# Softplus as one ScalarE function in a Mamba block

### What does this kernel compute?

```python
xn = layernorm(x) * (1 + scale) + shift
x_in, z = split(xn @ in_proj_w.T)
u = silu(causal_conv4(x_in) + conv_b)
dt_r, B, C = split(u @ x_proj_w.T, [64, 80])
dt = softplus(dt_r @ dt_proj_w.T + dt_proj_b)
A = -exp(A_log)
# for each t:
h = h * exp(dt_t[:, :, None] * A) + (dt_t * u_t)[:, :, None] * B_t[:, None, :]
y_t = einsum('bdn,bn->bd', h, C_t)
# after it:
out = x + gate * (((y + u * D_param) * silu(z)) @ out_proj_w.T)
```

### What was edited?

Softplus becomes one ScalarE function. In the first batch it reads each bank and writes dt. In the other batches ScalarE copies the four banks into dt, loads the softplus table, runs the function in place over all four chunks (128x2048), and loads the exp table again. The three-step form, its buffer and the add on VectorE are gone. The dtu products on GpSimd move from front + 33.4, 34.9, 39.6 and 41.1 to front + 43.2, 44.7, 46.2 and 47.7. `a_exp` and `a_neg` move to the start of the kernel, with an exp and a silu table load around them, and the exp table is loaded by another set's name.

```diff
@@ first_prologue
+            put(-99, "act", "exp_table", 0, 0)
+            put(-98.9, "act", "a_exp")
+            put(-98.8, "act", "silu_table", 0, 0)
+            put(-95.9, "dve", "a_neg")
...
-            put(-79, "act", "exp_table", 0, 0)
-            put(-78.9, "act", "a_exp")
-            put(-78.1, "dve", "a_neg")
+            put(-79, "act", "softplus_table", 0, 0)
+            put(-74.55, "act", "exp_table", 0, 0)
...
-                put_stage(on_pe, 2 + c, "dt", c, 0, (("act", 0.4), ("dve", 1)))
-                put(on_pe + 0.4, "act", "soft", c, 0)
+                put_stage(on_pe, 2 + c, "dt", c, 0, (("act", 0.4),))
                 put(on_pe + 1, "dve", "dtu", c, 0)
@@ prologue(front, b)
                 on_pe = front + (29.5, 31, 35.7, 37.2)[c]
-                put_stage(on_pe, c % 2, "dt", c, b, (("act", 2), ("dve", 3 if c % 2 else 4)))
-                if c % 2:
-                    put(on_pe + 2.01, "act", "soft", c - 1, b)
-                put(on_pe + 3.9, "pool", "dtu", c, b)
+                put_stage(on_pe, c % 2, "dt", c, b)
+                put(front + 43.2 + 1.5 * c, "pool", "dtu", c, b)
                 put(front + 56.7 + c, "dve", "du", c, b)
+            soft = front + 39.3
+            put(soft, "act", "softplus_table", 0, b)
+            put(soft + 0.1, "act", "softplus", 0, b)
+            put(soft + 0.2, "act", "exp_table", 0, b)
@@ gpsimd, dtu
-                    pool.wait_ge(dt_ready, nth("dt", c, b))
+                    pool.wait_ge(dt_ready, C * (b + 1))
@@ scalar
-                    nc.scalar.preload_act_table_set("silu_and_others" if kind == "silu_table" else "natural_log_exp_and_others")
+                    nc.scalar.preload_act_table_set("silu_and_others")
...
+                if kind == "softplus_table":
+                    nc.scalar.preload_act_table_set("softplus")
+                    return
+                if kind == "exp_table":
+                    nc.scalar.preload_act_table_set("exp_and_others")
+                    return
-                if kind == "soft":
...
-                    nc.scalar.activation(both, both, ACT.Exp, scale=-1.0).then_inc(exp_ready, width)
-                    act.wait_ge(exp_ready, i + width)
-                    nc.scalar.activation(both, both, ACT.Ln, bias=1.0).then_inc(sp_ready, width)
+                if kind == "softplus":
+                    act.wait_ge(taken["dt"], C * b)
+                    nc.scalar.activation(dt[:, b % 2], dt[:, b % 2], ACT.Softplus).then_inc(dt_ready, C)
                     return
...
-                    nc.scalar.activation(soft[:, i % SOFT, :], ps[:], ACT.Abs).then_inc(abs_ready, 1)
+                    if b == 0:
+                        nc.scalar.activation(dt[:, 0, j, :], ps[:], ACT.Softplus).then_inc(dt_ready, 1)
+                    else:
...
+                        nc.scalar.copy(dt[:, b % 2, j, :], ps[:]).then_inc(taken["dt"], 1)
@@ vector
-                    nc.vector.scalar_tensor_tensor(dt[:, b % 2, j, :], ps[:], 0.0, soft[:, i % SOFT, :], ALU.max,
-                                                   ALU.add).then_inc(dt_ready, 1)
```

More of the change, by code:

```diff
@@ L45, in mamba_block @@
     DVE_V = (0, 0, 0, 0, 0, 0, 0, 4, 0, 4, 0, 0, 4, 0, 3, 0)
-    SOFT = 4
     WARM_UP = 22
@@ L87, in mamba_block @@
         bc = sb("bc", [P, T])
-        soft = sb("soft", [P, SOFT, T])
         dt = sb("dt", [P, 2, C, T])
@@ L137, in mamba_block @@
         taken = {k: sem(f"{k}_taken") for k in KINDS}
-        dt_ready = taken["dt"]
         rank_ready = sem("rank_ready")
@@ L146, in mamba_block @@
         u_ready = sem("u_ready")
-        abs_ready = sem("abs_ready")
-        exp_ready = sem("exp_ready")
-        sp_ready = sem("sp_ready")
+        dt_ready = sem("dt_ready")
         dtu_ready = sem("dtu_ready")
@@ L186, in put_stage @@
                 put(pos + lag, engine, kind, j, b)
-        def soft_width(b):
-            return 2 if b else 1
         def first_dbu_at(c):
@@ L352, in nth, with dt_read @@
             return b * KINDS[kind] + j + 1
+        def dt_read(c, b):
+            return (dt_ready, c + 1) if b == 0 else (taken["dt"], (b - 1) * C + c + 1)
         def unit_no(b, n, c):
@@ L494, in stage @@
                         pe.wait_ge(dbu_first, C)
+                    elif was[0] == "dt":
+                        pe.wait_ge(*dt_read(was[1], was[2]))
                     else:
@@ L607, in stage @@
                 if kind == "a_exp":
+                    act.wait_ge(loaded_vec, 16)
                     nc.scalar.activation(a_exp[:], vec[:, at["a_log"]:at["a_log"] + C * N], ACT.Exp).then_inc(a_exp_ready, 1)
                     return
-                if kind in ("silu_table", "exp_table"):
-                    nc.scalar.preload_act_table_set("silu_and_others" if kind == "silu_table" else "natural_log_exp_and_others")
+                if kind == "silu_table":
+                    nc.scalar.preload_act_table_set("silu_and_others")
                     return
-                if kind == "soft":
[L615 to L618, removed]
-                    nc.scalar.activation(both, both, ACT.Exp, scale=-1.0).then_inc(exp_ready, width)
-                    act.wait_ge(exp_ready, i + width)
-                    nc.scalar.activation(both, both, ACT.Ln, bias=1.0).then_inc(sp_ready, width)
+                if kind == "softplus_table":
[7 more added lines that the diff above has]
+                    nc.scalar.activation(dt[:, b % 2], dt[:, b % 2], ACT.Softplus).then_inc(dt_ready, C)
                     return
@@ L651, in stage @@
                 elif kind == "dt":
-                    i = b * C + j
-                    if i >= SOFT:
-                        act.wait_ge(dt_ready, i - SOFT + 1)
-                    nc.scalar.activation(soft[:, i % SOFT, :], ps[:], ACT.Abs).then_inc(abs_ready, 1)
+                    if b == 0:
+                        nc.scalar.activation(dt[:, 0, j, :], ps[:], ACT.Softplus).then_inc(dt_ready, 1)
+                    else:
+                        if b >= 2 and j == 0:
+                            act.wait_ge(da_ready, unit_no(b - 2, N - 1, C - 1) + 1)
+                            act.wait_ge(dtu_ready, nth("dt", C - 1, b - 2))
+                        nc.scalar.copy(dt[:, b % 2, j, :], ps[:]).then_inc(taken["dt"], 1)
                 elif kind == "bct":
@@ L683, in _ @@
                     if n == 0:
-                        act.wait_ge(dt_ready, nth("dt", c, b))
+                        act.wait_ge(dt_ready, c + 1 if b == 0 else C * (b + 1))
                     if i >= RA:
@@ L762, in stage @@
                                                    ALU.mult, ALU.add).then_inc(taken["in"] if delay == TAPS - 1 else conv_step, 1)
[L763 to L768, removed]
-                    nc.vector.scalar_tensor_tensor(dt[:, b % 2, j, :], ps[:], 0.0, soft[:, i % SOFT, :], ALU.max,
-                                                   ALU.add).then_inc(dt_ready, 1)
                 elif kind == "dtu":
-                    dve.wait_ge(dt_ready, nth("dt", j, b))
+                    dve.wait_ge(dt_ready, j + 1)
                     nc.vector.tensor_tensor(dtu[:, j, :], dt[:, b % 2, j, :], u[:, j, :], ALU.mult).then_inc(dtu_ready, 1)
```

### What does the profiler show before the change?

The page is one execution under the profiler, slowest core; times in us unless marked ns, Lnnn a source line. Parts: engine busy times, 40 slices in busy tenths (PEclk is TensorE's granted clock), DMA queues, the critical chain, the costliest instruction groups (busy, mean ns, idle before and its releaser), DMA issues.

```text
span 470.3 us, 7640 instructions
## 1 busy us (share of the span) xinstructions
PE 413.9 (88%) x2600; PEld 309.5 (66%) x2600; DVE 415.9 (88%) x493; ACT 375.1 (80%) x583; POOL 353.4 (75%) x280
## 2 busy tenths in 40 slices
PE   7999598998785988998899898998899899989797
PEld 7536476576674866676676675676776796766573
DVE  3677989799999899699999999699999998997992
ACT  1466888899895799799996699799998799796941
POOL 1000576699998767699998777589999899897990
PEclk9795899999998899999999999999999999999999
DMA  8504011031111101011021311110112411310001
GB/s 265 169 24 160 17 30 45 24 94 45 47 45 45 44 26 45 24 47 47 27 64 53 105 46 37 33 47 27 42 47 79 118 49 48 135 46 23 1 0 46
DMA packets 16260, 27.22 MB, mean 58 GB/s; under 512 B 1757, under 2 KB 5469, under 8 KB 16222
## 3 DMA queue, kind: packets, MB, share of 16 engines
q1 hardware_dynamic: 16222, 26.74, 17.9%
HBM read 24.51 MB, written 2.23 MB: 57 GB/s over the span
## 4 chain that ended last, share of the span: by engine, by line
PE 35%; DVE 30%; ACT 19%; issue 10%; POOL 3%; DMA 1%; DVEq 0%; SPq 0%; ACTq 0%; POOLq 0%
DVE h L805 20%; PE dbu_ps L570 9%; ACT d_a L687 8%; PE y_ps L589 8%; ACT v_buf L378 5%; PE work_ps L510 5%; PE work_ps L542 4%; DVE u L761 3%; POOL prod L460 3%; DVE v_buf L380 2%; ACT soft L619 2%; PE work_ps L516 2%; ACT soft L656 1%; DMA v_buf<-in_ada_w 1%; DVE yg L815 1%
## 5 line engine op out<-in xcount | busy, mean ns | idle before, releaser
L460 POOL TENSOR_TENSOR prod<-h,c_rep 128x512 f32<-128x512 f32 x256 | 332.6, 1325 | 92.6 <-DVE h L805 69.5
L805 DVE TENSOR_TENSOR_SCAN h<-d_a,dbu_ps 128x512 f32<-128x512 f32 x252 | 294.2, 1203 | 24.6 <-PE dbu_ps L570 22.9
L570 PE MATMUL dbu_ps<-ident,v_buf 128*128 128x128 f32 x1008 | 159.8, 282 | 42.2 <-DVE h L805 35.8
L687 ACT ACTIVATE d_a<-dt,a_neg 128x512 f32<-128x512 f32 x256 | 179.4, 716 | 4.9 <-DVE h L805 4.7
L570 PEld LDWEIGHTS dbu_ps<-ident,v_buf 128*128 128x128 f32 x1008 | 112.9, 142 | 71.7 <-DVE h L805 50.4
L589 PE MATMUL y_ps<-ident,prod 128*128 128x128 f32 x1024 | 155.0, 275 | 0.0
L589 PEld LDWEIGHTS y_ps<-ident,prod 128*128 128x128 f32 x1024 | 123.9, 142 | 43.2 <-issue 38.5
L378 ACT ACTIVATE v_buf<-dtu_rows,bc_rows 128x512 f32<-128x512 f32 x188 | 134.0, 713 | 1.7 <-DVE h L805 0.8
L380 DVE TENSOR_SCALAR v_buf<-dtu_rows,bc_rows 128x512 f32<-128x512 f32 x64 | 34.5, 543 | 0.0
L510 PE MATMUL work_ps<-w_z,xn 128*128 128x512 f32 x64 | 31.1, 598 | 1.3 <-DVE u L761 1.3
L542 PE MATMUL work_ps<-yg_cols,w_out 128*128 128x512 f32 x64 | 31.6, 593 | 0.0
(11 more groups left out here) (81 smaller groups left out, 298.9 us busy)
## 6 DMA issues: line engine op xcount, KB each, us to landing
c_rep<-c_dram SPq DMA_DIRECT2D x64, 256.0 KB, 3.2
x_sb<-in_x_rows SPq DMA_DIRECT2D x4, 512.0 KB, 4.0
xt_sb<-in_x_cols SPq DMA_DIRECT2D x4, 512.0 KB, 3.8
out_cols<-o_sb SPq DMA_DIRECT2D x8, 256.0 KB, 2.1
v_buf<-in_ada_w SPq DMA_DIRECT2D x3, 512.0 KB, 7.1
w_x<-in_in_x_w SPq DMA_DIRECT2D x1, 512.0 KB, 7.3
w_z<-in_in_z_w SPq DMA_DIRECT2D x1, 512.0 KB, 8.7
w_out<-in_out_w SPq DMA_DIRECT2D x1, 512.0 KB, 9.6
```

Source lines behind the costliest of these rows:

```text
L460: nc.gpsimd.tensor_tensor(prod[:, i % RP, :], h[:, i % RH, :], c_rep[:, s % RC, :], ALU.mult).then_inc(prod_ready, 1)
L570: last = nc.tensor.transpose(dbu_ps[i % 2][:, k * P:(k + 1) * P], v_buf[:, v_slot(b * N + n), k, c * P:(c + 1) * P], ident[:])
L687: nc.scalar.activation(d_a[:, i % RA, :], dt[:, b % 2, c, :], ACT.Exp, scale=a_neg[:, c * N + n:c * N + n + 1]).then_inc(da_ready, 1)
L805: nc.vector.tensor_tensor_scan(h[:, i % RH, :], d_a[:, i % RA, :], dbu, 0.0, ALU.mult, ALU.add).then_inc(scan_done, 1)
```

### What were the times without the change?

| | |
|---|---|
| median of 3 runs | 472.72 us |
| span of the profiled execution (one execution) | 470.3 us |
| PE busy | 413.9 us (88%) |
| DVE (VectorE) busy | 415.9 us (88%) |
| ACT (ScalarE) busy | 375.1 us (80%) |
| POOL (GpSimd) busy | 353.4 us (75%) |
| chain that ended last, share by engine | PE 35%, DVE 30%, ACT 19%, issue 10%, POOL 3% |
| dt add on VectorE (L769) x16 | 670 ns in the later batches, 692 in the first |
| scan on VectorE (L805) x252 | 294.2 us, mean 1203 ns |
| product on GpSimd (L460) x256 | 332.6 us, mean 1325 ns |

### Faster or slower?

Change in run time: +3.8%.

The kernel after takes 490.55 us (median of 4 runs, 487.64 to 491.50) against 471.88 us (4 runs, 468.12 to 473.15): ratio 1.0385, 95% interval 1.0319 to 1.0450. It is slower by about 18 us; the prediction was 470 us, range 463 to 477.

What follows compares the result with a forecast made beforehand. No engine alone bounds it: first-batch scans wait for ScalarE's serial softplus, later batches follow ScalarE's dt work with GpSimd right behind. 472.7 - 1.4 (first batch) - 1.5 (three later batches) = about 470 us, 8 in 10 between 463 and 477.

Steps and rivals of the forecast that it cites:

- The late dtu products: Later batches, GpSimd: bunched dtu products delay TensorE's transposes and later dbu tiles, costing half the batch's gain; net -0.5 us each.
- That halving: Later batches: the delay from bunched dtu products was put at half of what the batch gained, leaving -0.5 us in each.
- The rival in the prediction: Later batches: bunched dtu work stalls TensorE in full, 3.6 us a batch, giving 482 us; slower by over 1%: 0.20.
- ScalarE ahead by 1.2 us a batch: Later batches' softplus: ScalarE's work about even at +0.2 us, some 1.4 us of waits gone, so near 1.2 us ahead.
- The 1.4 us of waits: Later batches, ScalarE: some 1.4 us of waits inside the split softplus chain were to go.
- VectorE without its adds: Later batches: VectorE loses four adds of 0.67 us, 2.7 us, hidden where ScalarE is last.
- The first batch: First scan, after TensorE's last dt bank: softplus from the bank starts it near 43.2 us, not 44.65, saving about 1.4 us.
- the part that was reckoned: First batch, from TensorE's last dt bank (40.40 us) to the first scan (44.65): about 1.4 us saved.

### Why was the prediction wrong?

The main cause: the change moved the four dtu products of each later batch on GpSimd so far back that TensorE, whose queue is in order, stood 5.67 to 5.69 us in front of the first transpose of dtu in each of three batches, and VectorE's scans 6.99 to 7.01 us behind that. With the products put at front + 39.5 to 42.5 and nothing else altered, the changed kernel took 474.37 us in place of 490.55 (ratio to before 1.0028 in place of 1.0385). With the products moved late in the kernel before, and its old softplus kept, it took 491.42 us (1.0387). The late products cost 1.0385 - 1.0028 = 3.57%, 16.9 us.

Point by point:

- **The late dtu products: mechanism right, size wrong.** The prediction said that the bunched products would hold up TensorE's transposes and the dbu tiles behind them, and then booked this at about half of the 1.2 us that ScalarE was thought to gain, some 0.7 us, which left the batch at -0.5 us. That halving is the step that failed; nothing in the rows stood behind it. Measured: 5.7 us of wait on TensorE, 7.0 on VectorE, and 5.6 net per batch. The size follows from GpSimd's own work: from the start of the first dtu product (121.26 us in the second batch) to the end of the last (131.66) it has four of them and four products of the scan to do, 10.4 us, and at the prices of the kernel before (1.28 and 1.34 us each) that is 10.5. TensorE is ready for the transposes 4.9 us after that start, at 126.14.
- **The rival in the prediction was this one, and too small.** It gave 3.6 us behind the old order per batch and 482 us, as the worst case outside of the range, and the chance of slower by over 1% was put at 0.20. The wait on TensorE alone is longer, 5.7 us. And TensorE's clock falls to 0.50 during it: the twelve matmuls from the first transpose to the next dbu tile take 2.8 us and not 1.5, so the scans lose 1.3 us more than TensorE waits.
- **ScalarE ahead by 1.2 us a batch: wrong in sign.** The sum of its work was right (four passes over 1024 elements less, one over 2048 and two loads more, about even; 375.1 and 374.7 us busy in all). The 1.4 us of waits that were to go in each batch are not in the rows: in the kernel before the waits ahead of abs, exp and ln are 0.5, 0.3 and 0.6 us, 1.4 for the three batches together, and the copies of the new form wait 4.2 us in all for TensorE. And the old form was split in two, with decay tiles between, where the new one stands in one piece: a block of 4.52 us, 5.6 between decay tiles where the gap was 3.4. The tiles in store run out and VectorE stands still 3.04 us in each batch. With the change in the first batch alone the kernel took 468.45 us (0.9931), with all of it and the dtu products early 474.37 (1.0028): so the later batches, without the late products, cost 0.97%, 4.6 us or 1.5 per batch, where -1.2 was predicted. These 1.5 us include all else that changed in those batches. Leaving out the table loads of these batches takes that standstill from 3.04 to 0.40 us; the time it gives back is 6.4 us with late products and 2.6 us, not clear of the noise, with early ones.
- **VectorE without its adds: no gain seen, as forecast.** It lost 13.8 us of busy time, 10.6 of them the adds, and idles 33.0 us more in front of its scans. No run takes the adds away alone, so that they are worth nothing is not shown.
- **The first batch: right direction, mis-sized.** Predicted -1.4 us; alone it measured -3.3 (-1.6 to -5.0). In the profile of the changed kernel, from TensorE's last dt bank to the first scan it takes 2.93 us (37.60 to 40.53) in place of 4.25 (40.40 to 44.65), so the part that was reckoned came out at 1.3. The rest is that the dt banks themselves were done 2.8 us sooner. Their last six matmuls began 0.9 us sooner and took 3.63 us and not 5.49, while TensorE's granted clock fell to 0.50 near 36 us and not near 34.1. Part of this is the luck of one execution: with the first batch unchanged the first scan began at 44.65 us in one profile and at 46.07 in another (clock down near 35.2), and with it changed between 40.53 and 43.34 in five. In one of these the clock stayed full to 44 us. How much of the earlier banks the change brings about is open.

The steps in ratios: first batch -0.69%, the rest of the later batches +0.97%, late dtu products +3.57%, together +3.85%. They add up because each is the difference of two runs in one chain; the check from outside is the kernel before with late products alone, at +3.87%. The profiles say the same without the first batch: from one scan near 100 us on, ahead of the softplus and the dtu products of the later batches, the changed kernel took 19.9 us more than the one before, and 4.4 us more with early products.

On the table loads: the Trainium skill, page "ScalarE: Activation LUTs", section "What ACT_TABLE_LOAD costs", puts a switch of set at about 1283 ns for the load and 1380 ns for a drain, 2.66 us together. The load agrees to the nanosecond with this profile; the drain does not show. In the second batch the last copy ends at 109.16 us, load, pass and load follow with gaps of at most 0.02 us, and the decay tile starts at 113.70, so here a switch cost 1.28 us of ScalarE, and the measurement decides.

### What carries over to other kernels?

When a producer is moved later, find who consumes it, and which in-order queue that consumer sits in: add up what the producer's engine must do between the new place and the consumer's turn, and compare it with the time that the other engines take for the same units. A helper that three engines wait for belongs where its own engine idles; here GpSimd stood idle for 2.81 us (113.06 to 115.87) right when dt became ready at 112.40. And count a block on ScalarE by the time without tiles for its consumer (5.6 us here against 3.4), not by its sum of work, which was even.

### What did the runs show of the hardware?

- A wait on TensorE can cost more than its length: in 5.7 us with almost no matmuls the granted clock went from 1.00 to 0.50 (2.4 to 1.2 GHz), and four transposes after it took 1.09 us in place of 0.60. It rose again 3 to 4 us after TensorE went on in the changed kernel, and 4 to 6 us after it in the old kernel with late products.
- Softplus over 128x2048 in place took 1.915 us, Silu of the same shape 1.906; from a bank over 128x512 it took 0.597 against 0.590 for Abs. The function made next to no difference; each load of its table and of the exp table behind it took 1.28 us.
- The same product on GpSimd took 1.25 to 1.55 us. In the second batch the long ones (1.55, at 121.26 and 122.77 us) fell where VectorE had scalings of `v_buf` between its scans, the short ones (1.26 to 1.28, from 124.28 on) where it ran scans alone or waited. Why is not shown.
